# Plain fp32 products, early norm and routing, and a four-bank round in the first turn of an eight-core macaron block

**Profile.** The page is one execution under the profiler, slowest core; times in us unless marked ns, Lnnn a source line. Parts: engine busy times, 40 slices in busy tenths (PEclk is TensorE's granted clock), DMA queues, the critical chain, the costliest instruction groups (busy, mean ns, idle before and its releaser), DMA issues.

```text
span 424.7 us, 6047 instructions; the slowest of 8 cores (418.6 to 424.7 us)
## 1 busy us (share of the span) xinstructions
PE 384.0 (90%) x1926; PEld 248.0 (58%) x1926; DVE 269.8 (64%) x643; ACT 213.6 (50%) x512; POOL 197.3 (46%) x166
## 2 busy tenths in 40 slices
PE   6497796999988999999999999998986999889996
PEld 3375464776754565665666566564544567667774
DVE  1387469856876766774777666665575355995555
ACT  3363343446554755663666566563564144445452
POOL 2036676457764446442444444624600066554552
PEclk9889898999999999999999999999997999999999
DMA  5910860000000000001000000030171000000000
GB/s 142 319 67 1 245 250 1 2 1 0 2 0 2 25 3 25 25 27 27 26 27 27 25 25 2 25 101 27 14 243 44 0 2 1 0 2 25 1 2 25
DMA packets 7279, 19.17 MB, mean 45 GB/s; under 512 B 1648, under 2 KB 2544, under 8 KB 6992
## 3 DMA queue, kind: packets, MB, share of 16 engines
q1 hardware_dynamic: 6816, 15.63, 11.5%
q0 software_dynamic: 432, 3.15, 2.3%
HBM read 15.04 MB, written 3.74 MB: 44 GB/s over the span
## 4 chain that ended last, share of the span: by engine, by line
PE 53%; DVE 8%; POOL 5%; issue 5%; DMA 2%; ACT 2%; DVEq 0%; SPq 0%; POOLq 0%; ACTq 0%
PE misc_ps L702 8%; PE gate_or_scores L656 4%; PE out_or_transposed L679 4%; PE up_or_scores L656 4%; PE weights_or_transposed L679 3%; PE qk_ps L436 3%; PE misc_ps L715 2%; PE qk_ps L438 2%; PE qk_ps L437 2%; PE out_or_transposed L436 2%; PE up_or_scores L436 2%; PE out_or_transposed L437 2%; PE out_or_transposed L438 2%; PE up_or_scores L438 2%; PE weights_or_transposed L543 2%
## 5 line engine op out<-in xcount | busy, mean ns | idle before, releaser
L1007 POOL TENSOR_TENSOR hidden_lo<-hidden,hidden_hi 128x512 fp32r<-128x512 f32 x56 | 73.2, 1308 | 72.9 <-ACT hidden_hi L871 72.1
L866 ACT ACTIVATE hidden<-gate_or_scores 128x512 f32<-128x512 f32 x63 | 37.6, 598 | 73.8 <-PE gate_or_scores L438 73.5
L1308 DVE TENSOR_TENSOR hidden<-hidden,up_or_scores 128x512 f32<-128x512 f32 x63 | 43.0, 684 | 40.7 <-PE up_or_scores L438 35.8
L1080 POOL TENSOR_TENSOR swapped<-swapped,rot_q 128x512 f32<-128x512 f32 x16 | 20.4, 1277 | 65.4 <-DVE swapped L1352 65.4
L871 ACT CAST hidden_hi<-hidden 128x512 fp32r<-128x512 f32 x63 | 38.6, 615 | 17.2 <-PE out_or_transposed L438 12.0
L1288 DVE TENSOR_TENSOR hidden<-hidden,weights_or_transposed 128x512 f32<-128x512 f32 x60 | 40.9, 681 | 6.4 <-PE weights_or_transposed L543 6.4
L702 PE MATMUL misc_ps<-e_cols,v 128*64 128x512 f32 (+3 forms) x256 | 40.5, 458 | 2.3 <-DVE xn L1155 1.1
L436 PE MATMUL out_or_transposed<-hidden_hi,w 128*128 128x512 f32 x68 | 36.5, 536 | 2.6 <-POOL hidden_lo L1007 2.5
L1359 DVE TENSOR_REDUCE neg_max<-gate_or_scores 128x1 f32<-128x256 f32 (+2 forms) x64 | 27.5, 480 | 8.8 <-PE gate_or_scores L656 8.7
L933 ACT COPY e_cols<-out_or_transposed 128x512 f32<-128x512 f32 x32 | 18.8, 588 | 27.9 <-PE out_or_transposed L679 27.9
L436 PE MATMUL gate_or_scores<-xn_hi,w 128*128 128x512 f32 x68 | 32.3, 475 | 0.5 <-POOL w L1013 0.5
(11 more groups left out here) (189 smaller groups left out, 895.9 us busy)
## 6 DMA issues: line engine op xcount, KB each, us to landing
inv_bc<-inv_scratch SPq DMA_DIRECT2D x32, 128.0 KB, 2.9
stage<-in_w_ffn SPq DMA_DIRECT2D x2, 768.0 KB, 11.8
stage<-in_w_attn SPq DMA_DIRECT2D x3, 512.0 KB, 6.7
w_split_scratch<-w SPq DMA_DIRECT2D x2, 768.0 KB, 13.3
w_split_scratch<-w SPq DMA_DIRECT2D x1, 1536.0 KB, 14.5
w<-w_split_scratch POOLq DMA_DIRECT2D x2, 768.0 KB, 6.6
w<-w_split_scratch POOLq DMA_DIRECT2D x1, 1536.0 KB, 10.7
stage<-in_w_ffn SPq DMA_DIRECT2D x2, 576.0 KB, 9.5
```

The source lines that it names most:

```text
L866: nc.scalar.activation(hidden_at(k)[:], gate_ps[k % 2][:], ACT.Silu).then_inc(silu_done, 1)
L1007: tt(lo[:], hidden_at(k)[:], hi[:].bitcast(F32), ALU.subtract).then_inc(lo_up, 1)
L1080: tt(swapped[kind][:], swapped[kind][:], rot[kind][:, T:], ALU.mult).then_inc(sin_up, 1)
L1308: nc.vector.tensor_mul(h[:], h[:], up_ps[k % 2][:]).then_inc(up_used, 1)
```

**Timings so far.**

- time, median of 3 runs: 432.77 us (426.58 to 436.79)
- profiled execution: time, span of its slowest core: 426.45 us, 424.7 us
- span of the eight cores: 418.6 to 424.7 us
- busy: PE, DVE, ACT, POOL: 384.0, 269.8, 213.6, 197.3 us
- chain that ended last, PE's share: 53%
- PE busy, tenths in 40 slices of 10.6 us: 6497796999988999999999999998986999889996
- DVE, the same: 1387469856876766774777666665575355995555
- POOL, the same: 2036676457764446442444444624600066554552
- granted clock of PE, tenths, the same: 9889898999999999999999999999999997999999

**Task.**

```python
# x: (16, 512, 128) fp32
x = x + 0.5 * ffn(layernorm(x))
x = x + attention(layernorm(x))          # 16 heads of 64, rotary, causal
x = x + 0.5 * ffn(layernorm(x))

def ffn(x):                              # 32 experts of width 64, and a shared one of width 128
    score = sigmoid(x @ gate_w.T)        # choice = score + bias: the best 2 of 4 groups, then the best 8
    weight = 2.5 * score[top8] / sum(score[top8])
    out = sum over top8 of weight * (silu(x @ wg.T) * (x @ wu.T)) @ wd.T
    return out + (silu(x @ sg.T) * (x @ su.T)) @ sd.T
```

**Change tried.** In turn 0 the down products, and the gates and ups of steps 0 and 6 to 12, become one plain fp32 product each, of the unsplit weights in the staging tile. The norm and the first routing steps come ahead of most weight splits, which are reordered. The routing weights come in from step 10, three to a step in place of two. The ups of the first ten steps go round four banks. The constants are fetched from ACT's queue beside SP's, and the attention weights wait for the 17 downs of turn 0, since they overwrite the staging tile.

```diff
-FIRST_WEIGHTED = {0: 9}
+FIRST_WEIGHTED = {0: 10}
+CATCH_UP = 3
...
-POOL_CHUNK = 3
+CHUNK_ORDER = (1, 2, 0, 3, 5, 4)
+EARLY_CHUNKS = 2
+WHOLE_GATES = (0, 6, 7, 8, 9, 10, 11, 12)
+WHOLE_DOWNS = STEPS
+UP_BANKS = 4
+EARLY_HIDDEN = 8
...
-    return max(at, turn * STEPS + FIRST_WEIGHTED[turn] + (p - 1) // 2) if turn in FIRST_WEIGHTED else at
+    return max(at, turn * STEPS + FIRST_WEIGHTED[turn] + (p - 1) // CATCH_UP) if turn in FIRST_WEIGHTED else at
...
+    if j < WHOLE_DOWNS:
+        return hidden_step(j) + 1
...
-    return hidden_step(j) + 1
+    return hidden_step(j) + 1 if j >= WHOLE_DOWNS else None
+
+
+def splits(j):
+
+    return j - WHOLE_DOWNS + 1
+
+
+def chunks_done(c):
+    return CHUNK_ORDER.index(c) + 1
...
+        def up_bank(k):
+            if k < FIRST_WEIGHTED[0]:
+                return (up_ps[0], up_ps[1], wbc_ps, out_ps)[k % UP_BANKS]
+            return up_ps[k % 2]
...
                 sp.dma_start(x_tile(0), dram["x"][:, 0:T]).then_inc(x_loaded[0], 16)
-                for name in FIRST:
-                    const(name, first_consts)
-                chunk(0)
-                for name in NEXT:
-                    const(name, norm_consts)
-                chunk(1)
-                for name in LATER[:3]:
-                    const(name, consts)
-                chunk(2)
-                for name in LATER[3:]:
-                    const(name, consts)
+                for c in range(3):
+                    chunk(c)
+                sp.dma_start(x_tile(1), dram["x"][:, T:2 * T]).then_inc(x_loaded[1], 16)
                 for c in range(3, len(CHUNKS)):
                     chunk(c)
-                sp.dma_start(x_tile(1), dram["x"][:, T:2 * T]).then_inc(x_loaded[1], 16)
+                for name in LATER:
+                    const(sp, name, consts)
                 sp.dma_start(rot[0][:], dram["rot_q"]).then_inc(rot_in, 16)
                 sp.dma_start(rot[1][:], dram["rot_k"]).then_inc(rot_in, 16)
                 sp.wait_ge(chunk_hi, len(CHUNKS))
                 sp.wait_ge(chunk_lo, len(CHUNKS))
+                sp.wait_ge(down_done, WHOLE_DOWNS)
...
+                def w_whole(p, kind):
+                    at = p * STEP_COLS + kind * P
+                    return stage[:, at:at + P]
+
+                def wait_weights(g, p):
+
+                    c = next(i for i, (a, b) in enumerate(CHUNKS) if p < b)
+                    if g == 0 and p in WHOLE_GATES:
+                        pe.wait_ge(staged[c], 16)
+                    elif g == 0:
+                        pe.wait_ge(chunk_hi, chunks_done(c))
+                        pe.wait_ge(chunk_lo, chunks_done(c))
+                    if g == 1 and p == 0:
+                        pe.wait_ge(chunk_hi, len(CHUNKS))
+                        pe.wait_ge(chunk_lo, len(CHUNKS))
+
                 def gate_mm(k):
                     g, p = divmod(k, STEPS)
                     need(pe, silu_done, k - 1)
                     if k in GATES_AHEAD:
                         pe.wait_ge(exp_up, exps_done(HEAD_PAIRS - 1, 1))
-                    if p == 0:
+                    if (g, p) == (0, 0):
+                        pe.wait_ge(normed, 1)
+                    elif p == (1 if g == 0 else 0):
                         pe.wait_ge(xn_hi_up, NORM_OF_TURN[g] + 1)
                         pe.wait_ge(xn_lo_up, NORM_OF_TURN[g] + 1)
-                    if g == 0:
-                        c = next(i for i, (a, b) in enumerate(CHUNKS) if p < b)
-                        pe.wait_ge(chunk_hi, c + 1)
-                        pe.wait_ge(chunk_lo, c + 1)
+                    wait_weights(g, p)
                     if g == SEQS:
                         for i, (a, b) in enumerate(BACK):
                             if p == a:
                                 pe.wait_ge(w_back[i], 16)
+                    if g == 0 and p in WHOLE_GATES:
+                        nc.tensor.matmul(gate_ps[k % 2][:], w_whole(p, 0), xn[0][:], start=True, stop=True).then_inc(gate_up, 1)
+                        return
                     xs = [part[:] for part in xn_parts[g % 2]]
                     mm3(gate_ps[k % 2][:], [w_ffn(p, 0, i) for i in range(2)], xs).then_inc(gate_up, 1)
...
                 def up_mm(k):
                     g, p = divmod(k, STEPS)
-                    need(pe, up_used, k - 1)
+                    need(pe, up_used, k - UP_BANKS + 1 if k < FIRST_WEIGHTED[0] else k - 1)
                     if k in GATES_AHEAD:
                         pe.wait_ge(exp_up, exps_done(HEAD_PAIRS - 1, 2))
+                    if g == 0 and p in WHOLE_GATES:
+                        nc.tensor.matmul(up_bank(k)[:], w_whole(p, 1), xn[0][:], start=True, stop=True).then_inc(up_up, 1)
+                        return
                     xs = [part[:] for part in xn_parts[g % 2]]
-                    mm3(up_ps[k % 2][:], [w_ffn(p, 1, i) for i in range(2)], xs).then_inc(up_up, 1)
+                    mm3(up_bank(k)[:], [w_ffn(p, 1, i) for i in range(2)], xs).then_inc(up_up, 1)
...
                 def down_mm(k):
                     g, q = divmod(k, STEPS)
-                    pe.wait_ge(hi_up, k + 1)
-                    pe.wait_ge(lo_up, k + 1)
+                    if k < WHOLE_DOWNS:
+                        wait_hidden(pe, k)
+                        if q == 0:
+                            pe.wait_ge(up_used, FIRST_WEIGHTED[0])
+                        nc.tensor.matmul(out_ps[:], w_whole(q, 2), hidden_at(k)[:], start=(q == 0), stop=(q == STEPS - 1),
+                                         skip_group_check=True).then_inc(down_done, 1)
+                        return
+                    pe.wait_ge(hi_up, splits(k))
+                    pe.wait_ge(lo_up, splits(k))
...
                     if g == 0:
-                        if p == 2:
+                        if p == 4:
                             center_mm(1)
-                        if p == 4:
+                        if p == 5:
                             var_mm(1)
-                        if p == 9:
+                        if p == 10:
                             rstd_mm(1)
                         if p == 11:
                             logits_mm(1)
...
                 def silu(k):
                     act.wait_ge(gate_up, k + 1)
-                    need(act, hi_up, splits_before(k))
-                    need(act, lo_up, splits_before(k))
+                    before = user_before(k)
+                    if before is not None and before < WHOLE_DOWNS:
+                        act.wait_ge(down_done, before + 1)
+                    elif before is not None:
+                        act.wait_ge(hi_up, splits(before))
+                        act.wait_ge(lo_up, splits(before))
...
                     if g == 0:
-                        if p == 2:
-                            chunk_high(5)
-                        if p == 3:
+                        if 1 <= p <= len(CHUNKS) - EARLY_CHUNKS:
+                            chunk_high(CHUNK_ORDER[EARLY_CHUNKS + p - 1])
+                        if p == 5:
                             center_out(1)
+                        if p == 11:
+                            xn_high(1)
                         if p == 12:
                             act_of_logits(1)
-                        if p == 14:
-                            xn_high(1)
                     if g == 1:
                         if p == 5:
                             center_out(2)
...
+                for name in FIRST:
+                    const(act, name, first_consts)
+                for name in NEXT:
+                    const(act, name, norm_consts)
+                for name in ROUTE:
+                    const(act, name, route_consts)
                 act.wait_ge(filled, 3)
                 nc.scalar.activation(silu_logit[:, 0:1], mean_col[:], ACT.Silu)
                 center_out(0)
-                for c in range(3):
-                    chunk_high(c)
+                chunk_high(CHUNK_ORDER[0])
                 xn_high(0)
-                chunk_high(3)
+                chunk_high(CHUNK_ORDER[1])
                 act_of_logits(0)
-                chunk_high(4)
...
                     g, p = divmod(k, STEPS) if own else (None, None)
-                    if (g, p) == (0, STEPS - 1):
-                        mask_groups(1)
                     for j in at_step(split_step, k, layer):
                         if not low_on_dve(j):
                             hidden_low(j)
                     if g == 0:
-                        if p == 1:
+                        if p == 0:
                             mask_groups(0)
+                        if p == 3:
                             pool.wait_ge(split_up, 1)
-                            chunk_low(4)
-                            chunk_low(5)
-                        if p == 5:
+                            chunk_low(CHUNK_ORDER[2])
+                            chunk_low(CHUNK_ORDER[3])
+                        if p == 6:
                             rstd_step(1)
```

(79 more changed lines are left out.)

**Outcome.** The edit saved 1.4% of the run time.

| | before | changed |
|---|---|---|
| median of 4 runs | 431.34 us (426.58 to 436.79) | 421.64 us (420.44 to 437.87) |
| profiled execution: time, span of the slowest core | 426.45, 424.7 us | 420.44, 418.6 us |
| median span of the eight cores | 423.1 us | 415.3 us |

The ratio of the changed kernel's times to those of before is 0.986 (95% interval 0.983 to 0.989), about 6 us. The medians in the table lie further apart, 9.7 us, since the ratio leaves out the runs in a state of lower clock that both kernels fall into, such as the one of 437.87 us. In the later measurements, with 13 to 31 runs each, the kernel before has a median of 427.1 to 428.2 us.

The account below looks back on a forecast made before the run. The prediction saw the change act in the first 75 us, where TensorE holds the chain only in part. It summed -6 - 1.5 - 3.5 + 5.3, about -6 us from 426.45: 420.5; median put at 422.0, range 412.0 to 431.0.

Parts of the forecast that it names:

- the 17 hidden splits saved on ScalarE and GpSimd were hardly on the path: First turn's down products: dropping the 17 splits of hidden tiles was given no gain of its own in the sum.
- The later two gaps: TensorE's waits before the second tile's norm product and a routing broadcast: of some 10 us with low clock, 3.5 gone.
- The head start: Kernel start: one weight split ahead of the norm, not three; first gate at about 14 against 19.92, 6 us saved.
- The price: TensorE: 33 plain fp32 products at 0.86 us in place of 0.70 add 5.3 us of work.
- The late fetch: Attention weights fetched only after the seventeenth down, some 25 us later, should just about be in time.
- the forecast loss of 10 us or more: Late fetch unfinished when ScalarE splits first attention weights: ScalarE, then TensorE stand, about 442 us; slower by over 2%: 0.08.

**Why the prediction was right in direction and size, and wrong in part of its reasons.**

The prediction said 422.0 us (412 to 431) from a sum of -6 us. Measured were a median of 421.64 us and a ratio of 0.986 (0.983 to 0.989), 6 us.

**The main cause.** Over half of the gain comes from the plain down products of the first turn. Put alone into the kernel before, they made it 0.8% faster (ratio 0.992, 0.988 to 0.995). They make GpSimd's 17 subtractions of 1.3 us each needless. Those had run while VectorE did the small steps of the second routing. Four of these steps took 1.2 to 1.3 us each in place of 0.18, 4.4 us longer together, and each ended when a subtraction ended; TensorE waited 4.2 us for a product behind them. With plain downs alone the stretch from step 13 to step 20 took 21.5 us instead of 27.1, at nearly the same product time. With the downs of the changed kernel split again (and two broadcasts to a step, and an earlier fetch of the attention weights) the ratio was 0.996.

**The step that failed** is "the 17 hidden splits saved on ScalarE and GpSimd were hardly on the path". They set the length of the longest late gap. The chain of waits showed VectorE as the releaser, and the prediction took VectorE's own work for the reason; the durations of its operations, six times too long beside GpSimd's, were not looked at.

**The later two gaps were mis-sized with it.** Of the wait before the second norm product (3.2 us), the wait before the routing broadcast (4.2 us) and their low clock, some 10 us together, the prediction counted 3.5 as gone. Both waits went wholly. From step 9 to step 20 the changed kernel had 5.4 us more product time (8 gates and ups at 0.16 us more, and 17 plain downs of 0.86 us where before 15 split ones of 0.70 us stood) and took 4.5 us less, so about 10 us went there, an estimate from these figures. For the norm product, the prediction counted two weight splits ahead of it on GpSimd and expected the wait to stay. There are two, but the small ones: 3.6 us together in place of 7.0, and on the slowest core of each they began at 28.0 us in place of 35.5.

**The head start was mis-sized.** The prediction gave it 6 us, from 19.92 to about 14. The slowest core, from which it was read, was also the latest starter: in the median of the eight cores the first gate moved from 17.7 to 15.2 us, 2.5 us. And by itself it was worth nothing: the norm alone moved ahead of two weight splits gave a ratio of 0.999 (0.995 to 1.003), as TensorE was held again within nine steps, 2.0 us by a silu behind weight casts and 1.2 us by an up behind routing. With four banks added it was 0.997 (0.993 to 1.000).

**The four banks were left out of the sum**, and with two banks in their place the changed kernel stood at 1.0015, all of the gain gone. The early routing takes VectorE away from the ups; with two banks TensorE stood 2.55 us for one, products then started 0.43 us apart in place of 0.23, and the first nine steps took 23.0 us in place of 18.9. From step 20 to 33 two cores also took 41 us in place of 37.4, in a longer wait for the attention weights whose cause is open. The parts do not add up: each removed wait pays only if the next thing TensorE needs is there too.

**The price was right.** A plain product holds TensorE for 0.86 us against 0.70, and 33 of them make 5.3 us. It is more than paid back by what went: from 9 to 20 the changed kernel took 40.1 us against 44.6.

**The late fetch was nearly in time**, as forecast, and the forecast loss of 10 us or more did not come. But it was not free, as the sum had it. On the slowest core ScalarE waited 2.12 us for the attention weights, and steps 20 to 33 took 38.5 us where six of the eight cores took 37.4. The kernel before took 37.9 to 38.3 us there with two split downs of the first turn (1.4 us) still to do, so it would have taken about 36.5 to 36.9 us without them, by estimate.

So the two larger errors were of opposite sign: a head start taken 3.5 us too long, and some 6 us too little counted for the later gaps, with the relief of GpSimd as nothing. The sum came out near the measured time for that reason, which is luck. What share the reordered weight splits and the plain gates have by themselves was not measured; the gap of 3.2 us before the second norm product went with them and with its norm steps placed later, and stayed when only norm, norm and banks, or plain downs were changed (3.2, 3.2 and 2.7 us).

**What to carry to other kernels.**

When the chain names an engine as the releaser, look whether its operations there are as short as the same ones elsewhere in the trace; if not, find the engine that runs beside them. A dearer form of a product on the busiest engine can pay if it removes work from an engine whose operations hold up those of the one the chain waits for. Read a head start from the median of the cores, and follow it step by step to the end of the stage: a buffer, a cast or a late transfer takes it back.

**What the runs showed of the hardware.**

- VectorE operations of 16 to 64 columns with both operands in SBUF took 0.17 to 0.22 us with GpSimd idle and up to 1.34 us beside GpSimd subtractions of 512 columns; the held ones ended within 0.1 us of the end of the subtraction. With 17 subtractions added on GpSimd whose results nobody reads, three of them held one operation of two operands each to 0.92, 0.95 and 1.01 us (the last of 128 columns), and one held an operation with a single tile as operand to 0.64 us in place of 0.17.
- GpSimd's subtraction of 128x512 took 1.04 us with one tile as both operands (one of the 17 took 1.17) and 1.3 us with two tiles.
- One stand of 2.55 us in an else busy stretch was followed by a granted clock of 0.83 of full speed over the 10 us around it: fp32r products started 0.43 us apart, then 0.23 again. The Trainium skill, "TensorE: Matmul & The Clock Gate", Part 1, gives the two levels as 1.2 and 2.4 GHz; the two spacings stand nearly as 2 to 1.
